# A recommender tower on one core: context copies, tile 2's tripling and turning, and the order of transfers on SP

## What was changed

The context products start ahead of the first look-ups, with the copies of them among ScalarE's measures; the bias has its own semaphore and is issued behind the eight-deep table. VectorE makes both comparisons of a tile before its picks, those of tile 1 ahead of tile 0's ten-deep picks. x of tile 0 is turned inside the first layer of chunk 0, and its spread is made ahead of chunk 1's products. Tile 2's late rows are tripled in chunk 5, and its lots turned one slot later each: lots 0 to 2 in slots 1 to 3 of chunk 5, lot 3 in slot 0 of chunk 6. On SP, the apart rows of a tile's first half (for tile 1 both halves) go ahead of the sources.

```diff
@@ -173,6 +173,7 @@
         w1_loaded = sem("w1_loaded")
         top_loaded = sem("top_loaded")
         ctx_loaded = sem("ctx_loaded")
+        bias_loaded = sem("bias_loaded")
         gathered = [sem(f"gathered{p}") for p in range(2)]
         gathered_soon = [sem(f"gathered_soon{t}") for t in range(SPLIT_TILES)]
         source_loaded = [[sem(f"source_loaded{h}_{r}") for r in range(len(LOADS))] for h in range(2)]
@@ -236,7 +237,9 @@
 
         def lot_slot(t, c, slot):
 
-            return slot if 1 <= t < TILES - 1 and c == 1 else None
+            if t == 1:
+                return {(1, 1): 0, (1, 2): 1, (1, 3): 2, (2, 0): 3}.get((c, slot))
+            return slot if 1 < t < TILES - 1 and c == 1 else None
 
         @block.sync
         def _(sp):
@@ -314,12 +317,15 @@
             for t in range(TILES):
                 if HOT_EARLY < t + 1 < TILES:
                     load_hot_ids(t + 1)
+                if t >= 1:
+                    bring_apart(t, 0)
+                if t == 1:
+                    bring_apart(t, 1)
                 if t < HOT_EARLY:
                     bring_seconds(t)
                 else:
                     bring_sources(t, 0)
-                if t >= 1:
-                    bring_apart(t, 0)
+                if t > 1:
                     bring_apart(t, 1)
                 bring_sources(t, 1)
                 if t == 0:
@@ -460,27 +466,34 @@
                 act.wait_ge(hot_ids_loaded[t % 2], 16 * (t // 2 + 1))
                 measure(hot_near, 0, STEADY, 0)
 
-            def measure_first(t):
+            def measure_eight(t):
                 act.wait_ge(hot_ids_loaded[t], 16)
                 measure(first_near[t], 0, HOT, 0)
+
+            def measure_ten(t):
                 act.wait_ge(first_ten_loaded[t], 16)
                 measure(first_near[t], HOT, HOT_FIRST, 1)
 
             act.dma_start(own_sb[:, :], own).then_inc(own_loaded, 16)
-            for to, of in ((ctx_sb, ctx_t), (wt1c_sb, w_top1c), (bt1_sb[:, :], b_top1)):
+            for to, of in ((ctx_sb, ctx_t), (wt1c_sb, w_top1c)):
                 act.dma_start(to, of).then_inc(ctx_loaded, 16)
             act.dma_start(hot_tab8_sb[:, :, :], hot_tab8).then_inc(hot_tab8_loaded, 16)
+            act.dma_start(bt1_sb[:, :], b_top1).then_inc(bias_loaded, 16)
             act.dma_start(hot_tab10_sb[:, :, :], hot_tab10).then_inc(hot_tab10_loaded, 16)
             act.wait_ge(own_loaded, 16)
             act.activation(spread[:, :, :, F:FO].rearrange("p g s o -> p g (s o)"),
                            own_sb[:, :].rearrange("p (g s) -> p g s", g=1).to_broadcast([128, CHUNKS * GROUPS, 2]),
                            ACT.Copy).then_inc(w0_ready, 1)
             act.wait_ge(numbers_loaded, 16)
-            for t in range(HOT_EARLY):
-                measure_first(t)
-            act.wait_ge(ctx_loaded, 16 * 3)
-            for m in range(M1 // 128):
-                copy_given(m)
+            measure_eight(0)
+            act.wait_ge(bias_loaded, 16)
+            copy_given(0)
+            measure_ten(0)
+            copy_given(1)
+            measure_eight(1)
+            measure_ten(1)
+            copy_given(2)
+            copy_given(3)
             triple_part(0, False)
             triple_part(0, True)
             for lot in range(LOTS):
@@ -500,6 +513,8 @@
                     copy_gram(n - 1)
                 if n == 2:
                     triple_part(1, True)
+                if n == CHUNKS + 1:
+                    triple_part(2, True)
                 if n == 3:
                     for j in range(1, SOURCES + 1):
                         copy_selected(1, j)
@@ -518,6 +533,8 @@
                 copy_h1t(n)
                 if n == 1:
                     triple_part(1, False)
+                if n == CHUNKS:
+                    triple_part(2, False)
                 if n == 2:
                     for lot in (0, 1):
                         copy_lot(1, lot, second_turned_ps[lot])
@@ -525,10 +542,7 @@
                     copy_lot(t + 1, lots[3], work_ps[:, :])
                 if c == 1 and t >= 1:
                     relu_m1(t - 1)
-                if c == 0 and HOT_EARLY <= t + 1 < SPLIT_TILES:
-                    triple_part(t + 1, False)
-                    triple_part(t + 1, True)
-                elif c == 0 and SPLIT_TILES <= t + 1 < TILES:
+                if c == 0 and SPLIT_TILES <= t + 1 < TILES:
                     triple_rows(t + 1, 0)
                     triple_rows(t + 1, 1)
                 if c == 2 and t + 2 < TILES:
@@ -638,12 +652,14 @@
                 dve.tensor_tensor(pick8[:, HOT * t0:HOT * t1, :], one.to_broadcast([BT, many, DEEP8]),
                                   number.to_broadcast([BT, many, DEEP8]), ALU.is_equal).then_inc(hot_pick_ready, 1)
 
-            def first_eight(t):
+            def first_near_is_one(t):
                 dve.wait_ge(first_ids_loaded[t], 16)
-                digits(t, t + 1, 4 * t + 1)
+                digits(t, t + 1, (1, 2)[t])
                 near_is_one(first_near[t], 0, HOT, DEEP8, 2 * t + 1)
                 near_is_one(first_near[t], HOT, HOT_FIRST, DEEP10, 2 * t + 2)
-                dve.wait_ge(hot_pick_ready, 4 * t + 1)
+
+            def first_eight(t):
+                dve.wait_ge(hot_pick_ready, (1, 2)[t])
                 for i in range(len(HOT_GROUPS)):
                     pick8_rows(t, i, len(groups_first) * t + i + 1, first_ps[i])
 
@@ -657,29 +673,32 @@
                     dve.wait_ge(hot_brought, count)
                     dve.tensor_tensor(within10[:, t, mine], ids_sb[:, t, low:high], bank[:, :, D * DEEP10],
                                       ALU.subtract).then_inc(hot_within, 1)
-                    dve.wait_ge(hot_within, 4 * t + 2 + i)
+                    dve.wait_ge(hot_within, 3 * t + 3 + i)
                     one = within10[:, t, mine].rearrange("p (f k) -> p f k", k=1)
                     number = hot_numbers_sb[:, 2:2 + DEEP10].rearrange("p (f k) -> p f k", f=1)
                     shape = [BT, many, DEEP10]
                     dve.tensor_tensor(pick10[:, t, mine, :], one.to_broadcast(shape), number.to_broadcast(shape),
                                       ALU.is_equal).then_inc(hot_pick_ready, 1)
-                    dve.wait_ge(hot_pick_ready, 4 * t + 2 + i)
+                    dve.wait_ge(hot_pick_ready, 3 * t + 3 + i)
                     pick_rows(t, low, high, DEEP10, bank[:, :, 0:D * DEEP10], pick10[:, t, mine, :], count)
 
             dve.wait_ge(numbers_loaded, 16)
+            first_near_is_one(0)
             first_eight(0)
+            first_near_is_one(1)
             first_ten(0)
             first_eight(1)
             first_ten(1)
             dve.wait_ge(w0_loaded, 32)
             dve.tensor_tensor(w0_sb[:, :, :], w0ab_sb, w0ba_sb, ALU.add).then_inc(w0_ready, 1)
+            multiply(0, range(STEPS))
             dve.wait_ge(own_loaded, 16)
-            multiply(0, range(STEPS))
+            spread_fields(0)
             for n in range(CHUNKS * TILES):
                 t, c = n // CHUNKS, n % CHUNKS
                 if n + 1 < CHUNKS * TILES:
                     multiply(n + 1, (0, 1))
-                if c % 2 == 0:
+                if c % 2 == 0 and n >= 1:
                     spread_fields(n // 2)
                 if n + 1 < CHUNKS * TILES:
                     multiply(n + 1, (2, 3, 4))
@@ -722,6 +741,9 @@
                         at = prods[0:rows_of(k), 0, k, 128 * g:128 * (g + 1)]
                         last = pe.matmul(gram_ps[:, g, 0:H], at, w0_sb[0:rows_of(k), k, :], start=(k == 0),
                                          stop=(k == NP - 1))
+                    if k == 1:
+                        pe.wait_ge(selected_copied, SOURCES)
+                        turn_x(0)
                 last.then_inc(h1t_ready, 1)
 
             def select_source(t, j):
@@ -856,16 +878,18 @@
                               ctx_sb[:, BATCH // 2 * half:BATCH // 2 * (half + 1)], start=True, stop=True)\
                       .then_inc(given_ready, 1)
 
+            pe.wait_ge(ctx_loaded, 16 * 2)
+            given(0)
+            given(1)
             first_eight(0)
             first_ten(0)
-            pe.wait_ge(ctx_loaded, 16 * 3)
-            for m in range(M1 // 128):
-                given(m)
+            given(2)
+            given(3)
             first_eight(1)
             first_ten(1)
             pe.wait_ge(ident_loaded, 16)
             pe.wait_ge(given_copied, 2 * (M1 // 128))
-            pe.wait_ge(hot_picked, len(groups_first) * (HOT_EARLY - 1) + 2)
+            pe.wait_ge(hot_picked, len(groups_first) + 2)
             for lot in range(LOTS):
                 turn_lot(0, lot, first_turned_ps[lot])
             pe.wait_ge(select_loaded, 16)
@@ -878,21 +902,21 @@
             for n in range(CHUNKS * TILES):
                 t, c = n // CHUNKS, n % CHUNKS
                 hot, lots = hot_slots(t, c), [lot_slot(t, c, slot) for slot in range(LOTS)]
-                if n >= 1:
```

(15 more changed lines are left out.)

## The computation

```python
e = stack([tbl_f[ids[:, f]] for f in range(39)], axis=1)      # (1024, 39, 16) rows of 39 tables
h, outs = e, []
for W in (W0, W1):                                            # W0: (128, 39*39), W1: (128, 39*128)
    h = einsum('bfd,bqd,hfq->bhd', e, h, W.reshape(128, 39, -1))
    outs.append(h)
z = sum(concatenate(outs, axis=1), axis=2)                    # (1024, 256)
h = concatenate([z, dense_ctx], axis=1)                       # dense_ctx: (1024, 16)
h = maximum(h @ W_top1 + b_top1, 0)                           # 272 -> 512
h = maximum(h @ W_top2 + b_top2, 0)                           # 512 -> 256
y = h @ W_top3                                                # 256 -> 1
```

## Baseline

| what | value |
| --- | --- |
| time, median of 3 (lowest to highest) | 435.51 us (434.22 to 435.96) |
| the profiled execution | 435.42 us, span 433.6 us |
| TensorE busy | 412.2 us (95%) |
| VectorE, ScalarE, GpSimd busy | 193.4, 142.6, 248.0 us |
| TensorE's first matmul starts (tables have landed) | 10.92 us |
| TensorE busy in 110 to 410 us; granted clock | 300.00 us; 1.00 |
| granted clock in 18 to 28, 28 to 35, 43 to 51.3, 51.3 to 58, 98 to 110 us | 0.76, 0.62, 0.76, 0.69, 0.86 |
| SP issues tile 1's second-chunk sources (11), after them the apart rows (16) | from 77.57 for 8.66 us, from 86.33 for 10.48 us |
| VectorE waits for the apart rows | 4.12 us, until 93.22 us |
| first issue to landing: bias of the first top layer, eight-deep table | 5.9 us, 8.3 us |

### Its profile

The page is one execution under the profiler, slowest core; times in us unless marked ns, Lnnn a source line. Parts: engine busy times, 40 slices in busy tenths (PEclk is TensorE's granted clock), DMA queues, the critical chain, the costliest instruction groups (busy, mean ns, idle before and its releaser), DMA issues.

```text
span 433.6 us, 9453 instructions
## 1 busy us (share of the span) xinstructions
PE 412.2 (95%) x4072; PEld 387.6 (89%) x4072; DVE 193.4 (45%) x264; ACT 142.6 (33%) x191; POOL 248.0 (57%) x232
## 2 busy tenths in 40 slices
PE   0999899969999999999999999999999999999987
PEld 0755899759999999999999999999999999999977
DVE  1738564362346535473337234743447344434000
ACT  3363016413233153323442323341423332203211
POOL 5778887787787777777778778878740000000000
PEclk9958879998999999999999999999999999999999
DMA  7951540326243532444053604352344115330000
GB/s 238 384 189 45 156 112 7 82 41 165 63 117 80 135 100 62 127 106 135 15 167 58 190 11 139 64 165 64 87 105 128 50 26 148 79 108 2 2 2 0
DMA packets 36225, 42.85 MB, mean 99 GB/s; under 512 B 23295, under 2 KB 27110, under 8 KB 36055
## 3 DMA queue, kind: packets, MB, share of 16 engines
q1 hardware_dynamic: 28246, 38.95, 31.5%
q0 software_dynamic: 7296, 1.88, 3.9%
q10 hardware_dynamic: 640, 1.42, 0.9%
HBM read 13.62 MB, written 0.00 MB: 31 GB/s over the span
## 4 chain that ended last, share of the span: by engine, by line
PE 91%; SPq 3%; DMA 2%; ACT 1%; DVE 1%; issue 1%; ACTq 0%; DVEq 0%
PE h1t_ps L710 45%; PE top_ps L752 16%; PE gram_ps L742 8%; PE work_ps L825 3%; PE work_ps L806 3%; PE top_ps L769 3%; PE h1t_ps L855 2%; PE gram_ps L723 2%; DMA hot_tab_sb<-hot_tab 2%; SPq L259 2%; PE top_ps L762 1%; PE top_ps L761 1%; PE gram_ps L847 1%; SPq L287 1%; PE top_ps L776 1%; PE top_ps L825 1%
## 5 line engine op out<-in xcount | busy, mean ns | idle before, releaser
L334 POOL DMA_INDIRECT rows_sb<-tbl,ids_sb x228 | 247.8, 1087 | 71.8 <-issue 68.9
L710 PE MATMUL h1t_ps<-w_sb,prods 117*128 117x128 f32 x1736 | 215.8, 280 | 1.3 <-DVE prods L573 1.2
L710 PEld LDWEIGHTS h1t_ps<-w_sb,prods 117*128 117x128 f32 x1736 | 204.2, 194 | 6.9 <-issue 3.1
L573 DVE TENSOR_TENSOR prods<-source_sb,x_sb 117x512 f32<-117x512 f32 x64 | 59.7, 958 | 96.0 <-DMA source_sb<-x_sb 44.5
L752 PE MATMUL top_ps<-gram,w_sb 128*128 128x128 f32 x624 | 71.4, 276 | 1.4 <-ACT gram L367 1.4
L752 PEld LDWEIGHTS top_ps<-gram,w_sb 128*128 128x128 f32 x624 | 70.8, 193 | 1.5 <-ACT gram L367 1.5
L367 ACT ACTIVATE gram<-gram_ps 128x1280 f32<-128x1280 f32 x32 | 39.6, 1238 | 59.4 <-PE gram_ps L742 59.4
L573 DVE TENSOR_TENSOR prods<-source_sb 117x1024 f32<-117x1024 f32 x64 | 58.3, 953 | 0.0
L356 ACT ACTIVATE h1t_sb<-h1t_ps 128x512 f32<-128x512 f32 x31 | 18.5, 597 | 97.9 <-PE h1t_ps L710 97.9
L742 PE MATMUL gram_ps<-spread,h1t_sb 32*128 32x80 f32 x1024 | 37.1, 282 | 0.7 <-ACT h1t_sb L356 0.7
L742 PEld LDWEIGHTS gram_ps<-spread,h1t_sb 32*128 32x128 f32 x1024 | 32.3, 190 | 4.7 <-ACT h1t_sb L356 0.9
(11 more groups left out here) (74 smaller groups left out, 255.3 us busy)
## 6 DMA issues: line engine op xcount, KB each, us to landing
source_sb<-x_sb SPq DMA_DIRECT2D x154, 156.0 KB
rows_sb<-tbl,ids_sb POOLq DMA_INDIRECT x228, 6.3
hot_near<-hot_ids SPq DMA_DIRECT2D x6, 512.0 KB, 5.2
w_sb<-w SPq DMA_DIRECT2D x1, 2496.0 KB, 18.5
apart_sb<-thrice_sb SPq DMA_DIRECT2D x112, 19.5 KB
source_sb<-x_sb SPq DMA_DIRECT2D x22, 78.0 KB
prods<-hot_ids SPq DMA_DIRECT2D x2, 640.0 KB, 7.9
prods<-hot_ids SPq DMA_DIRECT2D x2, 512.0 KB, 9.3
```

Of the source, the lines that this page charges most:

```text
L334: pool.indirect_dma_start(rows_sb[t % 2][:, f, :], None, tables[f], bass.IndirectOffsetOnAxis(ap=ids_sb[:, t, f:f + 1], axis=0))\
L573: dve.tensor_tensor(to[0:ROWS, k:k + many, :], part[0:ROWS, low:low + many, :], one.to_broadcast([ROWS, many, CHUNK]), ALU.mult).then_inc( ...
L710: last = pe.matmul(h1t_ps[n % 2][:, g, :], at, w0_sb[0:rows_of(k), k, :], start=(k == 0), stop=(k == NP - 1))
```

## Timing with the edit

Run time went down by 1.2%.

The kernel became faster: 432.35 us median (429.38 to 434.08, 4 runs) against 435.74 us (434.22 to 439.26, 4 runs) on the same chip; ratio 0.9875, 95% interval 0.9826 to 0.9924. The medians differ by 3.4 us; the interval allows 3.3 to 7.6. The profiled execution took 433.19 us, span 431.4 us. Executions of one kernel spread over 5 to 11 us here, and the longer ones had the lower mean granted clock (of 19 runs of the kernel before, the shortest took 433.78 us at 0.972, the longest 439.83 us at 0.961). Medians and ranges take in every run; a ratio is worked out from the single runs, not from the medians, and leaves out slow executions, those over 1.5% above the fastest of their kernel.

A forecast was written before the change was run, and what follows sets the result against it. TensorE was taken to bound the kernel, with gains only before 110 us. These came to 8.7 us before tile 3, capped there at 5.7: 435.5 - 5.7 = 429.8 us, range 427.3 to 432.8.

The forecast's parts named there:

- The cap at tile 3: At tile 3's turning: gain can't exceed 159.28 - 153.6 = 5.7 us, as GpSimd's gathers set the rows; 3 us become new wait.
- The clock behind the cap: Behind tile 3's new wait: the forecast sum has no clock loss there and carries 5.7 us to the end.
- the bad case: Late picks cancel the start's gain and new gather waits drop the clock: 434 us; within 0.5% had chance 0.09.
- GpSimd's pace doesn't move: Gathers issue without a break, unmoved by the change; tile 2's late rows land at 108.08 us, tile 3's at 151.82.
- The start: Context products split around the first look-ups; second look-ups 3.5 us earlier, tile 0 turned near 32 instead of 35.08: 3.0 us.
- The sum of the parts: All gains ahead of tile 3 added up: 8.7 us, of which at most 5.7 us gets past tile 3.
- the context: At the start: context products split, two ahead of the tables' landing, two behind the first look-ups; 3.0 us gained.
- the first layer: Turning x inside the first layer and multiplying without the spread in front: 1.2 us wait and half-clock work freed, 1.7 us.
- SP's order: Rows for the sums leave SP earlier: picks wait falls from 3.9 to 1.4 us, 2.5 us gained, plus about 1.5 of clock.
- Tile 2: Late rows land at 108.08 us; turning half a chunk later catches most of the wait there.

## Afterwards

### Why the prediction was right, and where it was not

**Outcome.** Forecast was 429.8 us, a gain of 5.7 us, in a range of 427.3 to 432.8; measured were 432.35 us, 3.4 us below the kernel before by the medians, and a ratio of 0.9875. Main cause of the gain being no larger: TensorE reached tile 3 8.3 us ahead of the kernel before and had to wait there 2.7 us for rows that GpSimd gathers one by one, then ran at half clock, and went on with a lead of 4.0 us. With four of tile 3's gathers left out, the changed kernel had a ratio of 0.9772 where the whole change beside it had 0.9897, about 5.5 us less; the same omission in the kernel before changed nothing (0.9991). That the loss sits at tile 3 is seen in eight profiles: the four with a wait there lost 4.0 to 5.8 us between two landmarks around it, the other four nothing.

**The cap at tile 3: right in kind, its size by luck.** Tile 3 can't be turned before GpSimd's rows are there. Forecast: half of tile 3 tripled at 153.6 us at the earliest, and 3 us of new wait. Measured: 151.79 + 1.78 = 153.57 us, the turning at 153.71 us behind a wait of 2.69 us. A second profile of the same kernel had the turning at 157.13 us, 2.1 us sooner than in the kernel before where the first had 5.6.

**The clock behind the cap: the term that was left out of the sum.** The sum took the whole 5.7 us through to the end. The granted clock was 0.63 from 153.70 to 158.30 us, that is half clock for most of it, after 2.69 us without a matmul; the lead fell from 5.57 us at tile 3's first turning to 4.0 us one chunk landmark later. The forecast named such a drop only for the bad case. The Trainium skill, "TensorE: Matmul & The Clock Gate", Part 1: The HAM clock gate, has the array at 1.2 GHz when idle and at 2.4 GHz when busy. The traces agree as to the two levels: from 24 to 30 us the granted clock was 0.50 in the kernel before and 1.00 in the changed one.

**GpSimd's pace doesn't move: wrong, though by luck it cancelled.** The 31 gathers of tile 3 had all been issued by 150.45 us, and by 147.59 us before. One gather held GpSimd for 5.09 us, where the shortest take 0.94. The cap stayed in place only because the rows then landed 1.3 us behind the last issue (151.79 - 150.45), and 4.2 us behind it before (151.82 - 147.59); SP had issued nothing since 141.8 us in the one, and issued copies of sources until 152.7 us in the other. In the second profile of the change two long gathers, of 5.69 and 5.09 us, made tripling begin at 155.21 us, and of a lead of 5.1 us 0.6 was left. With SP's order put back, a lead of 4.8 us met tripling from 150.49 us and lost nothing. The long gathers come with the change: all six in the nine profiles fall where SP's new order is in force, in rows in which VectorE does not pause (last section).

**The start: right in size in one profile, by another path.** Forecast: tile 0 turned near 32 us, 3.0 us gained, with the second set of look-ups 3.5 us sooner. Measured: turned at 32.22 us, 2.9 us gained, but those look-ups began only 1.1 us sooner (26.91 against 27.98) and gained the rest by running at full clock: 28 to 35 us had a granted clock of 1.00 in this profile and 0.62 before. The bias and the copies did push the first look-ups from 10.92 to 15.72 us. Much of the start is the clock's luck: when the first layer of the first chunk was done, one profile of the changed kernel led by 3.7 us and the other by 0.4, with 1.00 and 0.50 granted from 42 to 48 us.

**The sum of the parts: the total right by luck, the shares not shown.** The sum took 3.0 us for the context, 1.7 for the first layer, 4.0 for SP's order and the clock around it. The lead ahead of tile 3 was 8.3 us against 8.7 forecast, and 5.1 in the second profile. Within the first profile two errors cancelled: the lead was 6.4 us ahead of the chunk whose picks SP's order is for, where 4.7 was forecast, and then grew by 2.3 us, where 4.0 was. With the context products put back alone, the lead ahead of tile 3 was 8.4 us; with SP's order put back alone it was 4.8 us and lasted to the last chunk; with both put back it was 1.7 us, the forecast for what was left. In the profiles the parts do not add up, but each of these is one execution of a kernel whose executions differ by 3 us. In the timed runs they do: with the context put back 0.5% of gain was left (0.9951), with SP's order put back 0.65% (0.9935), with both none (1.0001), and the whole change had 1.25% and, measured again, 1.0%. The intervals (0.9904 to 0.9999, 0.9893 to 0.9978, 0.9957 to 1.0044) are too wide to settle what each part is worth at the end, and a plain sum isn't ruled out.

**SP's order: right for the wait, wrong for the clock.** Forecast: the copies of sources start about 2.3 us late, the picks come 2.5 us sooner, 1.4 us of the 3.9 us wait for them stays, and 1.5 us of clock is won. Measured: the copies started 3.4 us behind the x that they read (74.71 - 71.30), and 1.7 us of the wait stays; with SP's order put back it was 3.9 us again. The clock was not won: it was 0.80 from 90 to 98 us, as the shorter wait still dropped it.

**Tile 2: right in kind.** Forecast: late rows at 108.08 us, and the later turning catches most of the wait. They were tripled at 105.39 us, and TensorE did not wait for them. By an estimate from the trace, turning at the old place, behind the sums that end at 104.2 us, would have waited until 106.1 us. It may be that tile 3 would have taken those 2 us anyway; this was not tried alone.

### What to carry to other kernels

Where a side engine runs without a break toward a deadline (here GpSimd's gathers: 31 a tile at some 1.4 us), note for each tile when its last piece lands and when the main engine asks for it. The smallest of those margins bounds the gain made ahead of it; add to the new wait the half clock behind it. Then ask whether the change itself moves the side engine: here a better order of transfers let VectorE run without a pause, and that held gathers up by 4 us and more. A part whose gain may be swallowed by a later queue should be measured by putting it back alone, in as many timed runs as its size asks for, as one profile of each kernel can mislead by 3 us.

### What the runs showed of the hardware

VectorE working without a pause holds up a gather on GpSimd. Timeline of the changed kernel:

```profile
131.33 1.81 DVE L587 TENSOR_TENSOR prods<-source_sb,x_sb 117x512 f32<-117x512 f32 x2
...
131.93 5.09 POOL L340 DMA_INDIRECT rows_sb<-tbl,ids_sb  x1 [0.30 <-issue]
...
133.06 0.80 DVE L604 TENSOR_TENSOR spread<-apart_sb,own_sb 128x624 f32<-128x624 f32 x1
...
133.78 1.81 DVE L587 TENSOR_TENSOR prods<-source_sb 117x1024 f32<-117x1024 f32 x2
...
135.52 0.68 DVE L582 TENSOR_TENSOR prods<-x_sb,source_sb 78x512 f32<-78x512 f32 x1
...
136.12 0.68 DVE L631 TENSOR_TENSOR picked<-work_ps,pick 128x512 f32<-128x512 f32 x1
136.83 0.69 DVE L637 TENSOR_REDUCE rows_sb<-picked 128x64 f32<-128x512 f32 x1
137.32 0.94 POOL L340 DMA_INDIRECT rows_sb<-tbl,ids_sb  x1 [0.30 <-issue]
```

The gather runs from 131.93 to 137.02 us, under a row of VectorE operations with both inputs in SBUF, back to back. The last of them, the product from 135.52, ends at 136.20 us, and the gather ends 0.82 us later, under the pick, which reads PSUM, and the reduce, which has one input. This number holds throughout: in the nine profiles, from 40 us on, 462 gathers of over 1.0 us began under a product or a spread with two SBUF inputs, and every one ended 0.81 to 0.83 us behind the end of such an operation.

All six gathers of over 5 us lie so: at 131.93 us in the change, 87.91 (5.69 us) and 135.15 in its second profile, 139.13 with four gathers fewer in tile 3, 131.85 with the context products put back, and 85.92 with SP's new order in tile 1 alone. All six fall where SP's new order is in force. The four profiles with SP's old order have none over 2.7 us. A gather in the kernel before began at the same place of the same row as the one of 5.69 us:

```profile
87.28 1.82 DVE L573 TENSOR_TENSOR prods<-source_sb,x_sb 117x512 f32<-117x512 f32 x2
...
87.88 2.03 POOL L334 DMA_INDIRECT rows_sb<-tbl,ids_sb  x1 [0.30 <-issue]
...
93.22 0.81 DVE L590 TENSOR_TENSOR spread<-apart_sb,own_sb 128x624 f32<-128x624 f32 x1 [4.12 <-DMA apart_sb<-thrice_sb]
```

There VectorE had to pause at 89.10 us for the apart rows, and the gather ended 0.8 us later. In the changed kernel the rows were there, VectorE went on, and the gather was held to the end of the row.

Where a gather begins matters as well. Later in the kernel before, gathers under an unbroken row took 1.43, 1.55 and 1.43 us, let in between one operation and the next:

```profile
140.49 0.80 DVE L590 TENSOR_TENSOR spread<-apart_sb,own_sb 128x624 f32<-128x624 f32 x1
140.56 1.55 POOL L334 DMA_INDIRECT rows_sb<-tbl,ids_sb  x1 [0.30 <-issue]
141.21 1.82 DVE L573 TENSOR_TENSOR prods<-source_sb 117x1024 f32<-117x1024 f32 x2
142.42 1.43 POOL L334 DMA_INDIRECT rows_sb<-tbl,ids_sb  x1 [0.30 <-issue]
```

Of the 462, 18 began 0.07 to 0.08 us before the end of an operation with the next one following without a pause. All 18 missed that end and were held until VectorE paused (12 of them, 2.0 to 2.6 us) or came to the pick (the six long ones). Why an arrival just there misses every later end too, no run isolated. The Trainium skill, "SBUF — State Buffer", section "SBUF: two separate sides", calls the port pair of VectorE and GpSimd an exclusive lock, which VectorE takes too with two SBUF inputs against a GpSimd operation that reads SBUF. The traces agree: the gathers read their indices from SBUF, the products and the spread have both inputs there, and the 84 gathers that ran under the pick or the reduce alone all took 0.94 to 0.95 us. But a lock held for one instruction doesn't account for the six, which were held over five or six further ones.
